# Choosing other pairs for the square roots, counts and exponentials of the first routed turns, and listing turn 0's units after the choice of turn 1

## The diff under test

The second root stands at pair 8 where it stood at 10; the others stay at pairs 3, 17, 24, 31 and 38. The exponentials of turns 0 and 1, and the matching counts on TensorE, stand at pairs 12 and 29 where they stood at 14 and 30. On VectorE the steps of turn 0 that list its units, `place(0, 100)`, follow `choose(1, 100)`; they stood between the statistics of turns 3 and 4.

```diff
-    FIRST_PARTS, COUNT_AT = 2, [14, 30]
+    FIRST_PARTS, COUNT_AT = 2, [12, 29]
+    ROOT_AT = [None, 3, 8, 17, 24, 31, 38]
...
-                if g % TURN == 3 and g // TURN + 1 < TURNS:
-                    root(g // TURN + 1)
+                if g in ROOT_AT:
+                    root(ROOT_AT.index(g))
                 if g in COUNT_AT:
                     softmax_exp(COUNT_AT.index(g))
...
             stats_turn(3)
-            place(0, 100)
             stats_turn(4)
             read_logits(2)
             choose(1, 100)
+            place(0, 100)
             place(1, PLACED)
```

## The program it belongs to

```python
xn = layernorm(x)                                        # 12500 x 256
x = x + gnn(xn, src, dst, edge_weight, W, b) + linear_attention(xn, Wq, Wkv, Wproj, bproj)
# the feed-forward layer, experts chosen per row:
y = layernorm(x)
gate_logits = y @ Wg + bg + bias                         # 8 experts
topk_vals, topk_idx = jax.lax.top_k(gate_logits, 2)
topk_w = jax.nn.softmax(topk_vals, axis=-1)
h = jax.nn.relu(jnp.einsum('td,edh->teh', y, W1) + b1)
out = x + sum over the two experts of topk_w * (h @ W2 + b2)
```

## Baseline

| what | value |
|---|---|
| median of 3 runs | 3681.77 us (3675.87 to 3681.82) |
| the profiled execution's own time | 3679.72 us |
| its span in the profile | 3678.0 us |
| busy share of the span: PE, DVE, POOL, ACT | 74%, 69%, 69%, 18% |
| mean granted TensorE clock | 0.912 |
| router stage, from the first root to the last exponential on ScalarE | 2755.6 to 2874.2 us |

### Its profile

How to read it: one execution, slowest core, us unless ns; L and a number is a source line. 1 busy time by engine, 2 the same in 40 slices (tenths; PEclk the granted TensorE clock), 3 DMA queues, 4 the chain that set the end, 5 groups by cost and what they waited for, 6 DMA issues and landing times. The chain is left out here.

```text
span 3678.0 us, 69276 instructions
## 1 busy us (share of the span) xinstructions
PE 2711.5 (74%) x16165; PEld 2231.5 (61%) x16165; DVE 2521.1 (69%) x6577; ACT 669.0 (18%) x1424; POOL 2550.1 (69%) x2390
## 2 busy tenths in 40 slices
PE   2446677577777777666667676677658999999998
PEld 1346666356666666455555555555533788888887
DVE  9999999455555555777777777777756566655444
ACT  8312222411111111000000000000008322212221
POOL 7337777677777777777777777777764477776444
PEclk9997777899999999988988989988878999999999
DMA  5445555644444444444444444444438466555443
GB/s 174 164 150 178 180 183 161 215 130 126 128 128 124 126 124 126 126 131 131 129 126 132 131 129 128 131 131 130 125 115 279 93 115 115 112 113 109 78 72 52
DMA packets 327622, 492.02 MB, mean 134 GB/s; under 512 B 60714, under 2 KB 247854, under 8 KB 327214
## 3 DMA queue, kind: packets, MB, share of 16 engines
q0 software_dynamic: 127584, 270.17, 29.1%
q1 hardware_dynamic: 161029, 176.37, 15.8%
q10 hardware_dynamic: 38601, 41.04, 3.5%
HBM read 376.35 MB, written 111.03 MB: 133 GB/s over the span
## 5 line engine op out<-in xcount | busy, mean ns | idle before, releaser
L772 POOL DMA_INDIRECT message<-h_table,records x1616 | 1550.1, 959 | 509.9 <-issue 495.4
L1294 PE MATMUL bank<-message,select 128*128 128x256 f32 x3232 | 922.0, 435 | 567.7 <-issue 271.8
L1294 PEld LDWEIGHTS bank<-message,select 128*128 128x128 f32 x3232 | 662.9, 214 | 781.1 <-issue 382.2
L1837 DVE TENSOR_SCALAR select<-iota_n,records 128x128 f32<-128x128 f32 x1660 | 596.6, 360 | 482.3 <-PE bank L1294 468.4
L1845 DVE TENSOR_TENSOR acc<-acc,bank 128x256 f32 x1660 | 683.1, 412 | 11.6 <-PE bank L1294 7.9
L825 POOL DMA_INDIRECT out<-acc,row_of x210 | 332.5, 1583 | 269.6 <-DVE acc L2370 134.6
L737 POOL DMA_INDIRECT lists<-placed,dest_i x300 | 349.1, 1164 | 200.9 <-ACT placed L959 105.6
L1530 PE MATMUL bank<-w,acc 128*128 x1680 | 381.8, 381 | 5.2 <-DVE acc L2354 5.2
L1517 PE MATMUL bank<-fx_t,acc 128*128 128x256 f32 x1680 | 381.6, 380 | 1.6 <-ACT fx_t L1112 1.6
L1517 PEld LDWEIGHTS bank<-fx_t,acc 128*128 128x128 f32 x1680 | 319.8, 191 | 45.6 <-issue 2.1
L1530 PEld LDWEIGHTS bank<-w,acc 128*128 128x128 f32 x1680 | 312.3, 191 | 44.3 <-issue 5.6
(11 more groups left out here) (357 smaller groups left out, 3586.0 us busy)
## 6 DMA issues: line engine op xcount, KB each, us to landing
fetched<-h_table SPq DMA_DIRECT2D x3200, 1.0 KB
fetched<-h_table ACTq DMA_DIRECT2D x2432, 1.0 KB
rows<-block_dram SPq DMA_DIRECT2D x75, 514.5 KB
acc<-x_sorted SPq DMA_DIRECT2D x105, 260.0 KB, 3.1
message<-h_table,records POOLq DMA_INDIRECT x1616
xt_in<-xt_dram SPq DMA_DIRECT2D x98, 256.0 KB
lists<-zeros_list SPq DMA_DIRECT2D x8, 1664.0 KB, 15.2
read_back<-lists SPq DMA_DIRECT2D x13, 1024.0 KB, 6.8
```

What stands on the lines that cost most here:

```text
L772: pool.indirect_dma_start(out=message[:, k % SETS, j, :], out_offset=None, in_=h_table, in_offset=Offset(ap=records[:, k * SET + j, 0:1], ...
L1294: last = nc.tensor.matmul(ps, select[:, slot % 2, j, :], rows_of, start=True, stop=True)
L1837: return V.tensor_scalar(select[:, k % 2, j, :], iota_n[:, :], records[:, k * SET + j, 1:2].bitcast(F32), records[:, k * SET + j, 2:3].bit ...
```

## Expected

ScalarE and VectorE hold each other up, and a chain from root 6 sets the units' start. 3.45 + 5.64 - 4.7 gives 4.4 us less; from 3677.4 (median) and 3675.3 (profile) it took 3676.5 us, range 3671.5 to 3681.5.

## Measured

| | before | after |
|---|---|---|
| median (12 runs each) | 3681.4 us | 3674.93 us |
| lowest and highest | 3674.43, 3684.92 us | 3665.22, 3682.57 us |
| span of the profiled execution | 3678.0 us | 3663.5 us |
| start to root 0 | 2755.62 us | 2750.05 us |
| root 0 to the first unit's `fx_t` copy | 122.81 us | 116.14 us |

A forecast was written before the change was run, and what follows sets the result against it.

The forecast's parts named there:

- Root 2 and the exponential two pairs earlier bring 3.45 us at root 3: VectorE freed 3.45 us sooner; turn 0's choice, exponential and turn 3's statistics follow; ScalarE's 4.28 us wait shrinks to about 0.8.
- Root 4 comes 3.45 us sooner: Behind root 3, root 4 was to come sooner by the same 3.45 us.
- Listing and exponential bring 0.94 us more at root 5: Turn 1's places and root 5 come about 3.45 + 5.64 - 4.7 = 4.4 us sooner; the 7.57 us wait shrinks by 0.9.
- The wait of 2.55 us before root 6 stays: ScalarE's 2.55 us wait for VectorE's statistics before root 6 stays, since it starts from logits behind root 5.
- What comes off root 6 comes off the units' start: Root 6, statistics' end, turn 1's list, table through DRAM and first unit form a chain, passing on the 4.4 us.
- Turn 1's sends start as much earlier and stay off the path: Turn 1's sends were to start about 4.4 us earlier, without holding up the start of the units.
- The clock or the transfers falling differently: Strongest way to slower: units start later or run slower by a few us, near 3688 us; slower by over 0.2%: 0.04.

## Afterwards

### Why the prediction was right in direction and low in size

The forecast was 4.4 us less, within 0.2%; measured were 7.0 us less (4.0 to 9.9), 0.19%. The forecast lies in the interval, near its lower end. **The main cause of the measured outcome is that turn 2's square root (root 2) and turn 0's exponential, moved two pairs earlier together, ended most of ScalarE's wait at the square root of turn 3 (root 3), from 4.28 us to 0.83, and that TensorE's clock no longer fell in that wait: of the 6.67 us by which the first unit starts sooner in the traces, this gave 5.43.** Counted from root 0, the square root for turn 0, 3.21 us lie ahead of root 3, 2.22 between root 3 and root 4, 0.94 between root 4 and root 5, and 0.30 behind it.

- *Root 2 and the exponential two pairs earlier bring 3.45 us at root 3.* Right: 3.21 us. ScalarE's wait there went from 4.28 to 0.83 us, as forecast; root 1 stood 0.23 us later in this trace. Both moves are needed. With the root alone early, ScalarE still waited 4.29 us at root 3 and the kernel took 0.9996 of the time before (0.9986 to 1.0007). With the exponentials alone early, ScalarE waited 5.60 us at pair 12 instead, and it took 1.0005 (0.9995 to 1.0014).
- *Root 4 comes 3.45 us sooner.* This step failed: it came 5.43 us sooner. The prediction took the pairs behind root 3 as costing the same whatever had stood before them. Before the change TensorE had stopped for 5.70 us, its granted clock fell to 0.50 (1.2 GHz), the four matmuls that make a pair's gate logits took 1.87 us in place of 1.03, and ScalarE waited 0.24, 1.21 and 0.19 us for the logits. After, it stopped for 2.17 us and the clock stayed at 1.00. With useless matmuls put into the old stop, ScalarE's wait stayed at 4.30 us, but the clock stayed at 1.00 and the stretch took 12.90 us in place of 14.49; the changed kernel's took 12.27. The Trainium skill's "TensorE: Matmul & The Clock Gate", section "What's actually happening", says that the array is throttled by default and that activity releases the throttle. The trace agrees, by the 5.70 us stop and the 0.50 behind it.
- *Listing and exponential bring 0.94 us more at root 5.* The size came out (0.94), and VectorE indeed found turn 1's exponential ready when the listing of turn 0's units ended. But the sum, which set the listing's 4.7 us against the 5.64 us that VectorE had waited for the exponential, did not weigh what the listing costs in its new place, where it alone holds turn 1's places back. In the old place it lay in the time in which VectorE waits for root 4. With the pairs alone and the listing in its old place root 4 to root 5 took 0.89 us less still (21.06 us against 21.95), and root 5 stood at 73.93 us behind root 0 against 74.95; with the listing moved alone the kernel took 1.0 of the time before (0.999 to 1.0011) and root 5 stood at 81.37 us against 81.32. From root 4 to root 5 the exponential's one pair gains 1.83 us by itself, and the listing in its new place gives 0.89 of it back.
- *The wait of 2.55 us before root 6 stays.* Right: 2.49 us, and root 5 to root 6 took 17.32 us against 17.22, with the clock down in both. That the two agree is partly luck: in the five other traces with this stop left unfilled the stretch took from 15.96 to 17.17 us.
- *What comes off root 6 comes off the units' start.* Right in the main: 6.27 us off root 6, 6.67 off the first unit. The table's way through DRAM took 9.88 us against 10.74, and the steps around it took 0.46 more. The way differed from trace to trace (9.88 to 12.15 us), so its 0.86 us is no gain to count on.
- *Turn 1's sends start as much earlier and stay off the path.* Half right, half open. These sends of rows by GpSimd start 5.01 us sooner, where 4.4 was said, but now they follow turn 0's without a gap (0.30 us of idle time where it was 2.04). So places that are ready sooner no longer bring them forward: with the listing in its old place the last send began 105.10 us behind root 0 against 105.13. In all eight traces the profile puts SyncE's last wait before the first unit's load, 0.7 to 2.0 us, down to these sends. The table's reading back was issued only 2.1 us before that wait ended in the changed kernel, and which of the two ended it was not tested.
- *The clock or the transfers falling differently*, named as the way to slower, was the right thing to watch, but here it worked the other way.

Of the 2.22 us not all is sure to come each time. In the three traces with both moves the clock stayed full behind root 3 in two (the changed kernel and the one with the listing in its old place, 12.27 and 12.36 us from root 3 to root 4). It fell in the third, with extra matmuls only ahead of root 5, behind a stop of 2.18 us, and the stretch took 13.51 us. How often this happens in the kernel as changed was not measured.

How much of the 7.0 us of the whole kernel is the 6.67 us of these traces is argued and not shown. With the pairs alone the first unit starts 7.20 us sooner in the trace, but that kernel took 0.9993 of the time before (0.9979 to 1.0006), which fits 7 us as well as none.

### What to carry to other kernels

When a reckoning shortens a wait, look at what else had stopped during it: a wait of ScalarE that starves TensorE can be paid twice, once as the wait and again in the pairs behind it at half clock, here 3.45 and 2.22 us. Where two engines wait for each other in turn, move both ends of the handshake together, and read each from the trace; one alone only moves the wait. A piece of work put into idle time is worth something only if its old place was not idle time too.

### What the runs showed of the hardware

- A stop of TensorE of 2.14 to 2.22 us behind root 6 left the clock at 1.00 in four of the eight traces and was followed by 0.50 in the other four. At root 3 it stayed full behind 2.17 and 2.19 us in two traces and fell behind 2.18 us in two others. The stops of 4.65 us and more that were left unfilled were followed by 0.50 in each trace looked at. The Trainium skill's "TensorE: Matmul & The Clock Gate", section "What's actually happening", calls the number of slow matmuls at the start of a kernel run-variable. The traces agree for the time behind a stop: from root 5 to root 6 the mean granted clock lay anywhere from 0.77 to 0.84 in the seven traces that left the stop there unfilled, and the stretch took from 17.32 down to 15.96 us.
- Useless matmuls in a stop of about 5.7 us kept the clock at 1.00, and the stretch behind it took 1.59 us less in that trace. On the whole kernel this did not show beyond the spread (0.9992, 0.998 to 1.0003).
- Storing turn 1's table of 1.5 KB to DRAM took 9.88 to 12.15 us until it was read back, while GpSimd's sends were still moving rows, and this stands right ahead of the first unit. What of it is the sends' doing was not tested.
